# Split row maxima of four heads: one transpose of 48 rows in place of four of 12

**Trace summary.** The page is one execution under the profiler, slowest core; times in us unless marked ns, Lnnn a source line. Parts: engine busy times, 40 slices in busy tenths (PEclk is TensorE's granted clock), DMA queues, the critical chain, the costliest instruction groups (busy, mean ns, idle before and its releaser), DMA issues. The chain is left out here.

```text
span 952.7 us, 19670 instructions
## 1 busy us (share of the span) xinstructions
PE 792.2 (83%) x6789; PEld 350.6 (37%) x6789; DVE 694.0 (73%) x1215; ACT 590.3 (62%) x1161; POOL 326.2 (34%) x623
## 2 busy tenths in 40 slices
PE   2489988988888988899832399999998999999994
PEld 1244544444444544445330023333332333333332
DVE  5376676776768676676554599898989898989942
ACT  2156665665665666457621068777777778787882
POOL 5164355445554544435333010131313131313020
PEclk8689999999999999889965579999999999999997
DMA  6442324124252322402052030303030303020000
GB/s 173 109 118 64 74 65 118 50 61 114 68 134 57 94 79 60 118 2 68 3 132 74 6 74 3 75 14 75 14 75 13 75 14 74 14 75 14 2 14 12
DMA packets 51999, 58.96 MB, mean 62 GB/s; under 512 B 9062, under 2 KB 43830, under 8 KB 51894
## 3 DMA queue, kind: packets, MB, share of 16 engines
q1 hardware_dynamic: 50460, 56.52, 24.3%
q10 hardware_dynamic: 1440, 1.18, 0.5%
HBM read 29.48 MB, written 27.30 MB: 60 GB/s over the span
## 5 line engine op out<-in xcount | busy, mean ns | idle before, releaser
L987 DVE TENSOR_REDUCE nm<-work 128x2 f32<-128x1024 f32 (+1 forms) x448 | 496.1, 1139 | 132.5 <-PE work L714 94.1
L876 ACT ACTIVATE E<-st 128x512 f32<-128x512 f32 (+1 forms) x864 | 442.3, 582 | 186.2 <-PE st L739 91.6
L758 PE MATMUL pv<-E,vpad 128*32 128x256 f32 x2048 | 165.6, 397 | 1.9 <-ACT E L876 0.6
L712 PE MATMUL work<-kk,qpad 98*128 98x128 bf16 (+3 forms) x512 | 126.6, 312 | 21.1 <-DVE nm L987 14.7
L704 PE MATMUL work<-kk,qpad 50*128 50x512 bf16 x512 | 119.0, 408 | 26.5 <-DVE nm L987 19.6
L739 PE MATMUL st<-qpad,kk 101*128 101x256 bf16 (+3 forms) x512 | 110.0, 313 | 30.5 <-ACT E L876 19.3
L733 PE MATMUL st<-qpad,kk 53*128 53x512 bf16 x512 | 127.7, 390 | 4.3 <-DMA qpad<-mT 2.0
L1146 POOL TENSOR_SCALAR_AFFINE_SELECT E<-E 128x512 f32<-128x512 f32 x128 | 81.6, 638 | 139.3 <-ACT E L876 139.1
L714 PE MATMUL work<-tri_sb,id 128*128 128x128 bf16 x512 | 100.6, 225 | 0.0
L767 PE MATMUL pv<-E,vpad 128*32 128x512 f32 (+3 forms) x1024 | 97.5, 454 | 1.6 <-ACT E L876 1.0
L1161 POOL CAST nms<-nm 128x16 bf16<-128x16 f32 x64 | 13.0, 202 | 224.5 <-DVE nm L987 224.4
(11 more groups left out here) (121 smaller groups left out, 823.1 us busy)
## 6 DMA issues: line engine op xcount, KB each, us to landing
q_scr<-parts SPq DMA_DIRECT2D x192, 64.0 KB, 2.1
qpad<-q_scr SPq DMA_DIRECT2D x64, 192.0 KB, 4.9
k_scr<-parts SPq DMA_DIRECT2D x180, 64.0 KB, 2.0
kk<-k_scr SPq DMA_DIRECT2D x16, 384.0 KB, 6.6
kk<-k_scr SPq DMA_DIRECT2D x32, 192.0 KB, 5.9
x_all<-x SPq DMA_DIRECT2D x8, 256.0 KB, 4.9
out<-x_all SPq DMA_DIRECT2D x8, 256.0 KB, 2.3
qpad<-mT SPq DMA_DIRECT2D x64, 6.0 KB
```

Of the source, the lines that this page charges most:

```text
L712: mm = nc.tensor.matmul(o, qpad[0:MAX_ROW, par, c, h, i * 128:(i + 1) * 128], kk[0:MAX_ROW, par, p * S:p * S + keys], start=True, stop=False)
L758: mm = nc.tensor.matmul(pv[32 * h:32 * h + VW, cut], vpad[:, par, kb, 4 * c + h, :], E[:, kb, h, cut], start=(kb == 0 and step.use == 0), ...
L876: nc.scalar.activation(E[:, kb, heads[0]:heads[-1] + 1, 0:queries], src, ACT.Exp, scale=SCALE).then_inc(g["exp_done"], 1)
L987: nc.vector.tensor_reduce(dst, src, AX.X, ALU.max, negate=True).then_inc(g["max_done"], 1)
```

**Starting point.**

| what | value |
|---|---|
| median of 3 runs | 951.55 us |
| the profiled execution's own time | 954.39 us |
| its span | 952.7 us |
| TensorE (PE) busy | 792.2 us, 83% |
| VectorE (DVE) busy | 694.0 us, 73% |
| ScalarE (ACT) busy | 590.3 us, 62% |
| GpSimd (POOL) busy | 326.2 us, 34% |
| chain that ended last, TensorE's share | 21% |
| chain that ended last, DMA `qpad<-mT` | 2% |
| mean granted clock of TensorE | 0.921 |

**Reference program.**

```python
def attn(x):                      # first, causal
    q, k, v = (split(x @ W.T + b) for W, b in ((Wq, bq), (Wk, bk), (Wv, bv)))
    scores = jnp.einsum('bhqd,bhkd->bhqk', q, k) / jnp.sqrt(jnp.float32(HEAD_DIM))
    scores = jnp.where(mask, scores, NEG)
    return merge(jax.nn.softmax(scores) @ v) @ Wo.T + bo

def ffn(x):                       # second, two classes of tokens
    logits = jnp.einsum('bqhd,bkhd->bhqk', q * scale, k)
    x_pos, x_neg = masked_attn(pos), masked_attn(~pos)
    ...                           # each token takes its own class's
    return out @ W_proj + b_proj

x = x + _layernorm(attn(_layernorm(x)))
x = x + _layernorm(ffn(_layernorm(x)))
```

**Change tried.** For each quad, the 48 columns of split maxima (3 terms, 4 heads, 4 blocks of 128 queries) lie together in `nms`, padded with zeros to 128 columns, and one transpose of [128, 128] takes the place of four of [128, 12]. ScalarE copies [48, 128] in place of [12, 512]. The DMA reads from 48 partitions 128 elements each, in place of 12 partitions 512 elements each, to the same rows of `qpad`. GpSimd's five operations read and write in another order of axes, and one memset at the start clears `nms`.

```diff
--- before.py
+++ after.py
@@ -435,9 +435,9 @@
         w80 = sb("w80", [XQ, D])
 
         nm = sb("nm", [128, 2, NB, 4])
-        nmr = sb("nmr", [128, 2, NB, 4])
-        nms = sb("nms", [128, 2, NB, 12], BF16)
-        mT = sb("mT", [12, 2, S], BF16)
+        nmr = sb("nmr", [128, 2, 4, NB])
+        nms = sb("nms", [128, 2, 128], BF16)
+        mT = sb("mT", [3 * NB * 4, 2, 128], BF16)
         oT = sb("oT", [128, 2, S])
         rec = sb("rec", [128, NB, 4])
 
@@ -488,6 +488,7 @@
             def _(pool):
 
                 nc.gpsimd.memset(mhalf[:], -0.5).then_inc(halves, 1)
+                nc.gpsimd.memset(nms[:].rearrange("p a t -> p (a t)").bitcast(U32), 0).then_inc(v_zero, 1)
 
         def clear_queries():
 
@@ -502,9 +503,9 @@
         def clear_values(pool):
 
             nc.gpsimd.memset(vpad[:], 0.0).then_inc(v_zero, 1)
-            pool.wait_ge(v_zero, 1)
+            pool.wait_ge(v_zero, 2)
             nc.gpsimd.memset(vpad[:, :, :, :, HD:HD + 1].rearrange("p a k h o -> p (a k h) o"), 1.0).then_inc(v_zero, 1)
-            pool.wait_ge(v_zero, 2)
+            pool.wait_ge(v_zero, 3)
 
         def begin_late_loads(sp):
 
@@ -718,9 +719,8 @@
 
                                 bank = take(step, 0).bitcast(BF16)
                                 pe.wait_ge(g["split"], up("split", step))
-                                for i in range(NB):
-                                    mm = nc.tensor.transpose(bank[0:12, i * 128:(i + 1) * 128], nms[:, m % 2, i, :], id16[:])
-                                mm.then_inc(g["mT_psum"], 1)
+                                nc.tensor.transpose(bank[:, 0:128], nms[:, m % 2, :], id16[:]
+                                                    ).then_inc(g["mT_psum"], 1)
                             elif kind == "ST":
 
                                 if kb == 0 and step.use == 0:
@@ -857,7 +857,8 @@
                         m = step.m
                         act.wait_ge(g["mT_ready"], part.through("mT_ready", step))
                         apart(act)
-                        act.dma_start(qpad[MAX_ROW:ROWS, (m // 4) % 2, m % 4], mT[:, m % 2, :]
+                        act.dma_start(qpad[MAX_ROW:ROWS, (m // 4) % 2, m % 4].rearrange("t h (i q) -> t h i q", q=128),
+                                      mT[:, m % 2, :]
                                       ).then_inc(g["max_row%d" % (m % 2)], 16)
 
                     def part_work(part):
@@ -887,7 +888,7 @@
                                 act.wait_ge(g["mT_psum"], thru("mT_psum", step))
                                 name = "max_row%d" % (m % 2)
                                 act.wait_ge(g[name], up(name, step))
-                                nc.scalar.copy(mT[:, m % 2, :], st[:, banks[0], :].bitcast(BF16)[0:12, 0:512]
+                                nc.scalar.copy(mT[:, m % 2, :], st[:, banks[0], :].bitcast(BF16)[0:3 * NB * 4, 0:128]
                                                ).then_inc(g["mT_ready"], 1)
                                 late = step if causal else None
                             elif kind == "oT":
@@ -1152,12 +1153,12 @@
                                 pool.wait_ge(g["max_done"], thru("max_done", step))
                                 pool.wait_ge(g["mT_psum"], up("mT_psum", step) - 1)
                                 apart(pool)
-                                n4, r4 = nm[:, m % 2], nmr[:, m % 2]
-                                part3 = [nms[:, m % 2, :, 4 * t:4 * t + 4] for t in range(3)]
+                                n4, r4 = nm[:, m % 2].rearrange("p i h -> p h i"), nmr[:, m % 2]
+                                part3 = [nms[:, m % 2, 16 * t:16 * t + 16].rearrange("p (h i) -> p h i", h=4) for t in range(3)]
                                 if not causal:
-                                    n4, r4 = (v.rearrange("p i (j e) -> p i j e", j=2) for v in (n4, r4))
-                                    by_term = nms[:, m % 2].rearrange("p i (j t e) -> p i j t e", j=2, t=3)
-                                    part3 = [by_term[:, :, :, t] for t in range(3)]
+                                    n4, r4 = (v.rearrange("p (j e) i -> p j e i", j=2) for v in (n4, r4))
+                                    by_term = nms[:, m % 2, 0:48].rearrange("p (j t e i) -> p j t e i", j=2, t=3, e=2)
+                                    part3 = [by_term[:, :, t] for t in range(3)]
                                 steps.done(nc.gpsimd.tensor_copy(part3[0], n4))
                                 steps.settle()
                                 steps.done(nc.gpsimd.tensor_tensor(r4, n4, part3[0], ALU.subtract))
@@ -1318,8 +1319,8 @@
                                 apart(sp)
                                 for j in range(2):
                                     sp.dma_start(qrow[HALF * j + MAX_ROW2:HALF * j + ROWS2, (m // 4) % 2,
-                                                      2 * (m % 4):2 * (m % 4) + 2],
-                                                 mT[6 * j:6 * j + 6, m % 2, :]).then_inc(g["max_row%d" % (m % 2)], 16)
+                                                      2 * (m % 4):2 * (m % 4) + 2].rearrange("t h (i q) -> t h i q", q=128),
+                                                 mT[24 * j:24 * j + 24, m % 2, :]).then_inc(g["max_row%d" % (m % 2)], 16)
                             elif kind == "x_new1" and not causal:
                                 sp.wait_ge(g["x_done"], thru("x_done", step))
                                 apart(sp)
```

**Forecast.** The prediction took TensorE to bound the second attention (busy 195.50 of 205 us) and partly to wait in the first. It summed 951.55 - 6 - 4 - 1 + 1 = 941.5 us, predicted 942, range 931 to 953.

**Effect.** The edit saved 1.0% of the run time.

The changed kernel takes 938.54 us (median of 4, 932.96 to 940.05) against 951.57 us (median of 4, 942.24 to 955.38). The ratio is 0.9899, with a 95% interval of 0.9852 to 0.9945, so it is faster by about 1%, some 10 us; the two medians lie 13.0 us apart. Ratios and their intervals, here and in the experiments, leave out runs classed as slow (four of the ten with 48 columns), so they are not quotients of the medians.

A forecast was written before the change was run, and what follows sets the result against it.

The forecast's parts named there:

- The step: TensorE, all 64 quads: one transpose for four saves 0.24 us each, 15.4 us; 6 and 4 us counted by attention.
- The weight load grows from 12 to 128 columns, but it overlaps, and I count nothing for it: TensorE, each quad's transpose: the wider weight load is hidden behind other work and costs 0 us.
- ScalarE: 1 us forecast: First attention: the shorter copy frees ScalarE, so some exponentials end earlier, for a gain of 1 us.
- The copy's duration: ScalarE, each quad: the copy falls from 570 to 270 ns, 0.3 us less, 19 us over 64 quads.
- ScalarE isn't the limit in the second attention: Second attention: TensorE is the bound, so the shorter copy was given no gain there.
- The forecast was 4 us there: First attention, TensorE: of its half, 7.7 us, holes take back half, leaving a gain of 4 us.
- The sent rows: plus 1 us forecast: DMA of each quad's rows: 48 pieces of 256 bytes for 12 of 1 KB, taken as 1 us slower.
- the way in which the kernel could have become slower: Sent rows over 1 us late, score matmuls waiting in a third of quads: about 975 us; slower by over 1%: 0.10.

The follow-up runs named there:

- the ten with 48 columns: The changed kernel with the 80 columns of zeros left out, one transpose of [128, 48] instead of [128, 128]: 945.16 us (10 runs), ratio 0.9913.

**Why the time came out inside the range, and which terms were mis-sized.**

The forecast was 942 us, 931 to 953, and faster; 938.54 us was measured. The direction and the total held, and two of the terms behind them did not.

- **The main cause, in numbers.** Two parts of the change carry the gain. With three narrow transposes put in front of each quad's one the kernel is 6.9 us slower, of which about 2 us are more than the change had removed: TensorE's part is about 5 us. With ScalarE's copy alone made as long as before (591 ns in place of 270) it is 4.1 us slower, or 2.5 us at equal granted clock: ScalarE's part. With both it is 10.7 us slower and takes 1.0019 of the kernel before (0.9986 to 1.0052). The first two numbers are each uncertain by some 4.5 us, and by 1.8 us at equal clock, so that they add up to the third is no more exact than that.
- **TensorE: right in kind, too large in size.** The step was that four transposes hold 0.32 us and one would leave 0.24 us for each of 64 quads, 15.4 us, of which 10 reach the end. The starts of the steps around the transpose show 5.5 us in all. The 0.24 us was read at a place where a score matmul stands before and a wide f32 matmul after, and only 7 quads are of that kind (0.64 to 0.39 us). In nearly all others the value matmuls of 32 columns stand before: a transpose of 12 columns starts 0.24 us after they do, one of 48 or 128 columns 0.36 us, in the second attention 0.46 against 0.57. That takes back 0.12 us. In 32 quads the step behind the wide transpose also takes longer to follow, 0.14 to 0.16 us where it is 0.07 elsewhere, which leaves 0.06 and 0.04 us. "The weight load grows from 12 to 128 columns, but it overlaps, and I count nothing for it" is the sentence that failed: its length hardly changed (88 to 95 ns), but when it may begin did.
- **ScalarE: 1 us forecast, 2.5 to 4 measured.** The copy's duration came out as estimated (270 ns, 269 measured). What failed was "ScalarE isn't the limit in the second attention", taken from its busy time of 165 of 205 us. The copy stands ahead of an exponential, and TensorE needs the bank that this exponential reads. In 16 quads of the second attention the second of two score matmuls started 0.34 us behind the first before the change, 0.04 us after it, and 0.36 with the long copy alone. That is 4.8 us of TensorE's time, and later waits for VectorE or for the sent rows take a part of it back. In the 18 quads of the second attention that repeat from profile to profile, 3.5 us were gained; the long copy gives 1.1 of them back, the extra transposes 2.1, and both together 3.1.
- **The first attention.** The forecast was 4 us there for TensorE, half of 7.7, because its holes would take back the rest. The starts of its steps show only about 2.2 us to be had (26 quads, 0.13 or 0.06 us each). In 22 quads of it that repeat, 0.9 us were gained in all. What else was gained lies in the quads that differ from run to run, and these can't be split between the change and chance from one profile each.
- **The sent rows: plus 1 us forecast, 1.8 measured and not told from zero.** With copy and transposes put back, only the order of axes and the 48 small pieces remain, and the ratio's interval is 0.9986 to 1.0052. TensorE's waits on these rows were 12.0 us before and 11.6 after. So the way in which the kernel could have become slower, every piece landing over 1 us late, did not happen, though at one batch start of the second attention the transfer took 5.10 us where it had taken 4.58.
- **Profiles against times.** The profiled spans lie 14.4 us apart, more than the ratio's 10. By the mean granted clock (0.921 of 952.7 us, 0.931 of 938.3 us) TensorE stood at its lower level, 1.2 GHz, for about 150 us in the one before and 130 us in the one after; part of the 14.4 is that. It is also why the times were compared at equal clock as well: there the change is worth 9.0 us.

**What to carry to other kernels.**

Price a removed TensorE instruction by the start of the step before it to the start of the step after it, at every kind of place where it occurs, and not by its own length at one place; a change of its width can move when it may begin. An engine that is busy 80% of a stretch can still be waited for, if it holds one of a few banks: measure when the steps that need those banks start, before its work is called free. A row that vanishes from a table of waits proves nothing by itself: here 16 idle stretches of 0.41 us lost the copy's name and kept their length. Put the parts back one at a time and then together, and check that they add.

**What the runs showed that I had not expected.**

- After eight value matmuls of 128x32 in column groups, a transpose of 12 columns starts 0.12 us sooner (0.24 against 0.36 us) than one of 48 or of 128 columns. Why isn't shown; that the narrow load fits the columns of one small matmul is a reading that 12 against 48 leaves open.
- Zeros added to fill 128 columns cost nothing and gave something back: the load took 95 ns, that of 48 columns 99, and behind 48 columns the next step started 0.17 us later in each common kind of place, behind 128 in 0.07 to 0.16 us. Over 55 quads that is 2.8 us of TensorE's time.
- Four executions of the changed kernel took 939.57, 940.05, 937.5 and 932.96 us with a mean granted clock of 0.929, 0.931, 0.933 and 0.938. The fastest is the one with the least time at 1.2 GHz, and the spread between them, 7 us, is more than half of what the change brought.
- Rows sent at a batch start took 6.0 to 7.9 us from issue to the matmul that needs them, over executions with the same send and the same pieces (6.4 after, 6.0 in its repeat, 7.9 with the copy made as long as before), so one wait there differed by up to 2 us with no cause that these runs show.
